# A graph-transformer stack: the first adjacency product in three fp32r passes over halves, and the order of all four engines made anew

**Trace summary.** How to read it: one execution, slowest core, us unless ns; L and a number is a source line. 1 busy time by engine, 2 the same in 40 slices (tenths; PEclk the granted TensorE clock), 3 DMA queues, 4 the chain that set the end, 5 groups by cost and what they waited for, 6 DMA issues and landing times.

```text
span 1589.6 us, 57526 instructions
## 1 busy us (share of the span) xinstructions
PE 1536.7 (97%) x18309; PEld 1424.8 (90%) x18309; DVE 1449.8 (91%) x7634; ACT 1440.5 (91%) x5448; POOL 1115.7 (70%) x1350
## 2 busy tenths in 40 slices
PE   6799999999999999999999999999999999999986
PEld 4689999999999999999999999999999999999885
DVE  6699999999999999999999999999999999999874
ACT  4599999999999999999999999999999999999885
POOL 3477777777777777777777777777677777777753
PEclk8899999999999999999999999999999999999997
DMA  3000000000000000000000000000000000000000
GB/s 111 14 9 22 29 15 26 26 13 26 26 18 21 26 21 18 26 26 13 26 26 13 26 26 13 26 26 13 26 26 13 26 26 13 26 26 9 13 15 28
DMA packets 38645, 37.31 MB, mean 23 GB/s; under 512 B 3264, under 2 KB 38336, under 8 KB 38592
## 3 DMA queue, kind: packets, MB, share of 16 engines
q1 hardware_dynamic: 38592, 36.65, 7.6%
HBM read 19.86 MB, written 16.78 MB: 23 GB/s over the span
## 4 chain that ended last, share of the span: by engine, by line
PE 91%; DVE 3%; ACT 2%; issue 2%; POOL 1%; DMA 0%; POOLq 0%; SPq 0%; DVEq 0%; ACTq 0%
PE GB L419 22%; PE S L405 18%; PE PT L459 14%; PE S L445 8%; PE GB L475 7%; PE S L419 6%; PE GB L405 5%; PE GB L500 4%; PE S L520 3%; PE GB L381 2%; PE S L381 2%; ACT E_a_sb L619 1%; ACT E_c_sb L619 1%; POOL E_a_sb L982 0%; DVE nt_a_sb L782 0%
## 5 line engine op out<-in xcount | busy, mean ns | idle before, releaser
L982 POOL TENSOR_TENSOR E_c_sb<-E_c_sb,rinv_c 128x1024 f32<-128x1024 f32 x128 | 243.1, 1899 | 256.3 <-DVE rinv_c L792 256.3
L619 ACT ACTIVATE E_a_sb<-nt_a_sb,nmax_a 128x128 f32<-128x128 f32 x1024 | 399.5, 408 | 2.3 <-DVE nmax_a L782 2.3
L619 ACT ACTIVATE E_c_sb<-nt_c_sb,nmax_c 128x128 f32<-128x128 f32 x1024 | 400.1, 404 | 0.0
L982 POOL TENSOR_TENSOR E_a_sb<-E_a_sb,rinv_a 128x1024 f32<-128x1024 f32 x128 | 243.2, 1900 | 122.6 <-DVE rinv_a L792 122.6
L782 DVE CUSTOM_DVE_ANT_0 nt_a_sb<-S,bias_a 128x128 f32<-128x128 f32 x1024 | 225.9, 287 | 1.6 <-issue 1.6
L782 DVE CUSTOM_DVE_ANT_0 nt_c_sb<-S,bias_c 128x128 f32<-128x128 f32 x1024 | 221.6, 286 | 0.8 <-issue 0.6
L619 ACT ACTIVATION_READ_ACCUMULATOR E_a_sb<-nt_a_sb,nmax_a 128x1 f32 x1024 | 210.3, 205 | 0.0
L619 ACT ACTIVATION_READ_ACCUMULATOR E_c_sb<-nt_c_sb,nmax_c 128x1 f32 x1024 | 205.4, 201 | 0.0
L630 ACT COPY pT_sba<-PT 128x512 f32<-128x512 f32 x256 | 138.0, 593 | 34.7 <-PE PT L459 34.7
L630 ACT COPY pT_sb<-PT 128x512 f32<-128x512 f32 x256 | 137.6, 595 | 6.0 <-PE PT L459 6.0
L459 PE MATMUL PT<-ident,E_c_sb 128*128 128x128 f32 x1024 | 135.7, 276 | 7.5 <-POOL E_c_sb L982 7.5
(11 more groups left out here) (148 smaller groups left out, 5086.3 us busy)
## 6 DMA issues: line engine op xcount, KB each, us to landing
x<-in_x_dram SPq DMA_DIRECT2D x64, 256.0 KB, 2.7
out_dram<-out_sb SPq DMA_DIRECT2D x64, 256.0 KB, 2.2
whole_wqkv<-in_L_gnn_w_qkv_dram SPq DMA_DIRECT2D x1, 768.0 KB, 7.0
whole_w<-in_L_gnn_weight_dram SPq DMA_DIRECT2D x1, 256.0 KB, 3.0
whole_wp<-in_L_gnn_w_proj_dram SPq DMA_DIRECT2D x1, 256.0 KB, 6.0
whole_wo<-in_L_gnn_Wo_dram SPq DMA_DIRECT2D x1, 256.0 KB, 6.3
whole_wq<-in_L_gnn_Wq_dram SPq DMA_DIRECT2D x1, 256.0 KB, 6.5
whole_wk<-in_L_gnn_Wk_dram SPq DMA_DIRECT2D x1, 256.0 KB, 6.8
```

The source lines that it names most:

```text
L619: last = act.activation(of(E[L], num)[:, u, h, :], of(nt[L], num)[:, u, h, :], ACT.Exp, scale=-1.0, bias=of(nmax[L], num)[:, u, h:h + 1], ...
L982: pool.tensor_tensor(of(E[L], num)[:, u, :, :], of(E[L], num)[:, u, :, :], rinv[L][:, u, :].unsqueeze(2).to_broadcast([P, UNIT_HEADS, N]), ...
```

**Starting point.**

| what | before |
|---|---|
| median of 3 runs | 1591.18 us (1586.94 to 1591.85) |
| the profiled execution | 1591.4 us, span 1589.6 us |
| TensorE busy | 1536.7 us, 97% |
| VectorE busy | 1449.8 us, 91% |
| ScalarE busy | 1440.5 us, 91% |
| GpSimd busy | 1115.7 us, 70% |
| TensorE's share of the chain that ended last | 91% |
| mean granted clock of TensorE | 0.985 of full speed |

**Task.**

```python
def _L0_gnn_ref(x, W1, W2, b):
    A = jnp.einsum('od,bdn->bon', W1, x)
    C = jnp.einsum('od,bdn->bon', W2, x) + b[None, :, None]
    pre = A[:, :, None, :] + (C - A)[:, :, :, None]
    return jnp.max(jax.nn.relu(pre), axis=-1)
...
x = _layernorm(x + _L0_gnn_ref(x, adj, adj, L0_gnn_b), axis=-1)
x = _layernorm(x + _L1_gnn_ref(x, adj, L1_gnn_weight, L1_gnn_bias), axis=-1)
x = _layernorm(x + _L2_gnn_ref(...), axis=-1)   # masked attention, 8 heads, projection, layer norm
x = _layernorm(x + _L3_gnn_ref(...), axis=-1)   # attention, 8 heads, projection
```

**Patch.** The product `A0` of the first layer was one fp32 matmul of `adjT` with the group's `x0`. It becomes three fp32r matmuls over halves: `adjT` is split once, at the start, on ScalarE and VectorE; `x0` is split on GpSimd, in every turn, by two new operations (`x0_upper`, a multiplication by ones, and `x0_lower`, a subtraction). The order of the pieces in the turn is another on all four engines, with other lags; the table of banks is another; the unrolled head has 12 turns in place of 10, and the store belongs to the group of 9 turns ago in place of 8. The orders of ScalarE and VectorE, whose pieces stay the same, are left out below.

```diff
 PERIOD = 2
-HEAD = 10
-LAST_LAG = 8
+HEAD = 12
+LAST_LAG = 9
 S_BANKS = (2, 3, 4, 5)
 COPIES = {"oT": 2, "pT": 2, "v": 2}
 BANK = {
-    "yT": 0, "xT_c": 1, "q_c": 1, "k_c": 2, "proj_c": 0, "v_c": 0,
-    "h1": 1, "A0": 3, "xT_a": 4, "q_a": 4, "k_a": 3, "proj_a": 2,
-    "v_a": 0, "pv_c": 1, "pv_a": 0,
+    "yT": 0, "xT_c": 2, "q_c": 2, "k_c": 3, "proj_c": 1, "v_c": 0,
+    "h1": 1, "A0": 1, "xT_a": 5, "q_a": 3, "k_a": 0, "proj_a": 0,
+    "v_a": 1, "pv_c": 1, "pv_a": 5,
 }
 NAMES = list(BANK)
...
         x0 = sb("x0", [P, 2, PAIR, D])
+        x0h = halves("x0h", [P, 2, PAIR, D])
+        adjTh = halves("adjTh", [P, N])
...
@@ -516,45 +521,48 @@
                     return
                 p = num % 2
                 wait_bank(pe, "A0", g, num)
-                pe.wait_ge(x_loaded[p], (g - p) * 8 + 16)
-                pe.matmul(bank("A0")[:, :], adjT[:, :], x0[:, p, :, :],
-                          start=True, stop=True).then_inc(done["A0"], 1)
+                if num == 0:
+                    pe.wait_ge(s_adjTh, 2)
+                pe.wait_ge(x0l_made, g + 1)
+                for part, (w, x) in enumerate(((0, 0), (1, 0), (0, 1))):
+                    last = pe.matmul(bank("A0")[:, :], adjTh[w][:, :], x0h[x][:, p, :, :],
+                                     start=(part == 0), stop=(part == 2))
+                last.then_inc(done["A0"], 1)
             def body(at):
-                rep = at(0)[1]
-                if rep == 2:
+                values("a", 0, 0, *at(5))
+                values("a", 0, 1, *at(5))
+                values("a", 1, 0, *at(5))
+                values("a", 1, 1, *at(5))
+                values("c", 1, 0, *at(8))
+                values("c", 1, 1, *at(8))
+                queries("a", *at(4))
+                transpose_input("c", *at(6))
+                project_out("c", *at(8))
+                project_out("a", *at(5))
+                scores("a", *at(4))
+                project_v("a", *at(4))
+                turn("c", 0, 1, *at(7))
+                l1_neighbours(*at(2))
+                turn("c", 0, 0, *at(7))
+                l0_product(*at(1))
+                if at(3)[1] == 0:
                     bias_through_projection()
-                turn("c", 0, 0, *at(6))
-                turn("c", 0, 1, *at(6))
-                queries("c", *at(5))
-                project_v("a", *at(3))
-                l0_product(*at(0))
-                transpose_input("a", *at(2))
-                keys("c", *at(5))
-                l1_weight(*at(1))
-                turn("c", 1, 0, *at(6))
-                turn("c", 1, 1, *at(6))
-                scores("c", *at(5))
-                turn("a", 0, 0, *at(3))
-                turn("a", 0, 1, *at(3))
-                project_v("c", *at(5))
-                turn("a", 1, 1, *at(3))
-                turn("a", 1, 0, *at(3))
-                values("a", 0, 0, *at(3))
-                values("a", 0, 1, *at(3))
-                values("c", 0, 0, *at(6))
-                values("c", 0, 1, *at(6))
-                values("a", 1, 0, *at(3))
-                values("a", 1, 1, *at(3))
-                values("c", 1, 0, *at(6))
-                values("c", 1, 1, *at(6))
-                keys("a", *at(2))
-                queries("a", *at(2))
-                project_out("a", *at(3))
-                project_out("c", *at(6))
-                transpose_input("c", *at(4))
-                scores("a", *at(2))
-                l1_neighbours(*at(0))
+                transpose_input("a", *at(3))
+                queries("c", *at(6))
+                keys("c", *at(6))
+                l1_weight(*at(2))
+                turn("c", 1, 0, *at(7))
+                turn("c", 1, 1, *at(7))
+                scores("c", *at(6))
+                project_v("c", *at(6))
+                turn("a", 0, 0, *at(4))
+                turn("a", 0, 1, *at(4))
+                keys("a", *at(3))
+                turn("a", 1, 0, *at(4))
+                turn("a", 1, 1, *at(4))
+                values("c", 0, 0, *at(7))
+                values("c", 0, 1, *at(7))
             engine_program(pe, body, loop_left)
...
+            act.wait_ge(s_adjTc, 1)
+            act.copy(adjTh[0][:, :], adjT[:, :]).then_inc(s_adjTh, 1)
             split_weights(0, 1)
             act.wait_ge(s_b0, 16)
...
@@ -652,40 +662,39 @@
                                    bias=nb0[:, b:b + 1]).then_inc(x1_made, 1)
             def body(at):
-                rep = at(0)[1]
-                if rep == 1:
+                exps("c", 1, 0, *at(7))
+                exps("c", 1, 1, *at(7))
+                drain_v("a", *at(4))
...
@@ -696,6 +705,11 @@
             dve.memset(ones[:, :], 1.0).then_inc(s_ones, 1)
             dve.wait_ge(s_adjT, 1)
             dve.tensor_copy(adjT[:, :], PT[1][:, 0, :]).then_inc(s_adjTc, 1)
+
+            dve.wait_ge(s_adjTh, 1)
+            dve.wait_ge(s_adjTc, 1)
+            dve.tensor_tensor(adjTh[1][:, :], adjT[:, :], adjTh[0][:, :].bitcast(F32),
+                              ALU.subtract).then_inc(s_adjTh, 1)
             def split_weights(first, end):
...
@@ -923,46 +937,45 @@
                 normalise("no", x3[:, p, :, :], h2, g, x3_made)
             def body(at):
-                rep = at(0)[1]
-                lower_half("yT", *at(1))
-                mask("a", 1, *at(3))
...
@@ -982,6 +995,33 @@
                 pool.tensor_tensor(of(E[L], num)[:, u, :, :], of(E[L], num)[:, u, :, :],
                                    rinv[L][:, u, :].unsqueeze(2).to_broadcast([P, UNIT_HEADS, N]),
                                    ALU.mult).then_inc(normed[L], 1)
+
+            def in_rows(tile, p):
+
+                return tile[:, p, :, :].rearrange("p b (c n) -> p (b c) n", n=P)
+
+            def x0_upper(g, num):
+
+                if absent(num):
+                    return
+                p = num % 2
+                if num == 0:
+                    pool.wait_ge(s_ones, 1)
+                pool.wait_ge(x_loaded[p], (g - p) * 8 + 16)
+                if num >= 2:
+                    pool.wait_ge(done["A0"], g - 1)
+                pool.tensor_tensor(in_rows(x0h[0], p), in_rows(x0, p),
+                                   ones[:, :].unsqueeze(1).to_broadcast([P, PAIR * DC, P]),
+                                   ALU.mult).then_inc(x0u_made, 1)
+
+            def x0_lower(g, num):
+
+                if absent(num):
+                    return
+                p = num % 2
+                pool.wait_ge(x0u_made, g + 1)
+                pool.tensor_tensor(x0h[1][:, p, :, :], x0[:, p, :, :], x0h[0][:, p, :, :].bitcast(F32),
+                                   ALU.subtract).then_inc(x0l_made, 1)
             def add_row(dst, src, row):
                 return pool.tensor_tensor(dst, src, row[:, :].unsqueeze(1).to_broadcast([P, PAIR, D]), ALU.add)
@@ -1058,20 +1098,22 @@
                 pool.tensor_tensor(ox[:, :, :], o_sb[:, :, :], x2b[:, p, :, :], ALU.add).then_inc(ox_made, 1)
             def body(at):
-                add_beta(*at(2))
-                power("ni", *at(4))
-                add_b1(*at(1))
-                normalise("c", 1, *at(6))
-                normalise("a", 0, *at(3))
-                normalise("a", 1, *at(3))
-                power("n0", *at(0))
-                power("nc", *at(7))
-                l0_offset(*at(0))
-                add_bo(*at(5))
-                power("n1", *at(1))
-                power("no", *at(4))
-                normalise("c", 0, *at(5))
-                add_o(*at(3))
+                normalise("a", 0, *at(6))
+                l0_offset(*at(3))
+                normalise("a", 1, *at(6))
+                x0_lower(*at(2))
+                power("no", *at(7))
+                power("n1", *at(4))
+                add_bo(*at(8))
+                normalise("c", 0, *at(8))
+                add_o(*at(6))
+                add_beta(*at(5))
+                power("n0", *at(2))
+                x0_upper(*at(1))
+                normalise("c", 1, *at(8))
+                power("ni", *at(6))
+                add_b1(*at(3))
+                power("nc", *at(9))
             engine_program(pool, body)
```

More of the change, by code:

```diff
@@ L172, in gnn_stack_kernel @@
         s_adjTc = sem("adjT_copied")
+        s_adjTh = sem("adjT_halves")
+        x0u_made = sem("x0_upper")
+        x0l_made = sem("x0_lower")
         s_bvwo = sem("bvwo_done")
@@ L654, in body @@
             def body(at):
-                rep = at(0)[1]
-                if rep == 1:
+                exps("c", 1, 0, *at(7))
+                exps("c", 1, 1, *at(7))
+                drain_v("a", *at(4))
+                exps("a", 0, 0, *at(4))
+                upper_half("yT", *at(2))
+                exps("a", 0, 1, *at(4))
+                upper_half("xT_a", *at(3))
+                drain_pT("c", 0, 1, *at(7))
+                drain_pT("c", 0, 0, *at(7))
+                drain_q("c", *at(6))
@@ L657, in body @@
+                exps("a", 1, 0, *at(4))
+                l0_relu(*at(1))
+                exps("a", 1, 1, *at(4))
```

(58 more changed lines are left out.)

**Forecast.** TensorE was taken to bound the kernel through nearly all of it. From 1591.2 us, 11 us saved on the product and 3 us added for filling and the split of adjT gave 1583 us, range 1573 to 1598 us.

**Effect.** Slower: a run takes 6.4% more time than it did.

| | median | ratio to before (95% interval) |
|---|---|---|
| before | 1591.51 us | |
| changed | 1691.88 us (1691.69 to 1694.18) | 1.0638 (1.062 to 1.0655), 6% slower |

I forecast 1583 us, 8 us faster. The changed kernel is 100 us slower.

What follows compares the result with a forecast made beforehand.

Steps and rivals of the forecast that it cites:

- VectorE and ScalarE get nothing new per turn and keep about 1 us of slack: Work of VectorE and ScalarE in each turn: unchanged by the change, with about 1 us to spare.
- The product's term: First product on TensorE: fp32 matmul of 0.86 us becomes three fp32r passes of at most 0.70, about 0.16 a turn saved.
- the 11 us: Total saving on TensorE from the cheaper product over 64 turns, taken from a range of 10 to 13 us.
- the other matmuls only change their places: TensorE's remaining matmuls in the turn: reordered only, with no time added in the sum.
- My strongest way to the slower side: A late normalisation or drain stalls TensorE 0.4 us every turn, giving 1609 us; slower by over 0.3% had chance 0.16.
- the 23.5 that I had forecast: Length of one turn in the changed kernel, 23.5 us, against 23.70 before.
- off the path as long as the new order puts them in its idle time: GpSimd's two 128x512 operations, some 1.29 us each, fill idle time: 17.5 us a turn become 20.0 of 23.5.
- the very gap that I named: One idle gap in GpSimd's turn, 2.95 us long, cited as room for the two new operations.
- The filling term: Pipeline filling and emptying: 3 us added for the further turn of distance and the split of adjT.

**Why the prediction was wrong.**

**Main cause of the measured time: VectorE's code is fetched again in each of the 26 repetitions of the loop.** The forecast had no term for it. VectorE's loop of 297 instructions begins at instruction 1087 of its program in place of 901, since the unrolled head grew from 10 turns to 12. Each jump back then costs VectorE about 3.5 us with no work (87.6 us in 25 places), with five instruction packets of 8 KB, and every second turn lasts 27.6 us in place of 23.7. With 41 idle memsets ahead of the loop, and all else kept, the changed kernel took 1607.7 us in place of 1691.9. With 58 such memsets the kernel before, which had nothing of the change, took 1688.9 us in place of 1591.4 (one run). With 128 of them the changed kernel stayed slow, 1700.8 us (one run). So 84 of the 100 us are this.

The mechanism behind it is argued, not shown: 297 instructions lie in three or in four blocks of 128, and the three kernels whose loop begins at remainder 63 (by 128, in the built program) are the ones that fetch. Taken as they stand, these remainders would put the fetching loops in three blocks and the kernel with 41 memsets in four. Only if 25 to 64 further instructions stand ahead of the built program do just those three have a loop across four blocks; that number was not measured. Three blocks and the one that is fetched ahead seem to stay held, four and one do not, which would also give the five packets in a repetition. The Trainium skill, "Runtime: NRT & Kernel Launch", section "Instruction fetch mechanics", says that a taken branch to code outside the held window forces a fetch before execution goes on: by that rule the traces agree, at 3.5 us a jump. It gives blocks of 16 KiB, 256 instructions. This trace has 8 KB packets on the queue that grew (from 25 to 155 packets) and 16 KB (0.54 MB / 33) on the other, and a shift by 128 kept the kernel slow, which fits blocks of 128; the measurement decides. The Trainium skill, "Advanced Engine Details and Errata", section "ISA Cache", states 32 KB in all outside TensorE, in lines of 16 KB; with the 8 KB of these packets that would be, by estimate, four blocks.

**The step "VectorE and ScalarE get nothing new per turn and keep about 1 us of slack" failed.** It is true of their work and says nothing of their code. With VectorE at 189.41 of 200 us busy, 1 us of slack a turn stood against 3.5 us of standing still in every second one, and all of it reached the end: such a turn, 27.6 us, is 3.9 us longer.

**The product's term was right in size on TensorE, and with the splits worth next to nothing in the total.** I had said 0.86 us would become at most 0.70; it became 0.69. But the 11 us need TensorE to set the pace, and in the new order's loop it does not: it has 56% of the chain that ended last, where before it had 91%. With the loop's place mended, the new order took 1607.7 us with three passes and the splits, and 1609.1 us with the fp32 product and no splits. Where TensorE did set the pace, in the unrolled turns ahead of the loop (busy in all of 130 to 200 us in both kernels), the change of product paid, its splits included: 23.46 us a turn against 23.80.

**The step "the other matmuls only change their places" failed.** The new order itself costs 16 us, a mean turn of 23.99 us in place of 23.67 (TensorE 197.86 of 200 us busy, 199.28 before), and with the fp32 product back and no splits 24.06 us.

**My strongest way to the slower side named a late piece in every turn, 1609 us, and GpSimd's load first.** As the cause of the 100 us it is refuted. As to the rest it was near in size: 23.99 us a turn is 0.5 over the 23.5 that I had forecast, for my 0.4. GpSimd's added load is not needed for it: with the splits and the three passes both taken out, the same loss stayed. Which piece of the new order sets its turn stays open. VectorE's pair of normalisations falls on GpSimd's addition and takes 1.8 us for 0.74, but doubling how often that happens, in a run that also had the dearer fp32 product back, moved the turn by only 0.08 us, and the run that took it away moved 1.28 us of GpSimd's work into a full stretch and came to 1639.9 us.

**GpSimd's two operations at 1.29 us "off the path as long as the new order puts them in its idle time" was right in their price, 1.28 and 1.29 us, and failed for the very gap that I named.** What they cost in the new order no run shows alone. The gap of 2.95 us that I pointed at, ahead of GpSimd's normalisation of c0, is a bad place for them. With both splits there and the old order kept, the kernel took 1715.9 us, since VectorE's pair of normalisations took 2.64 us in place of 0.74 in every turn, and the turn 25.6 us in place of 23.7; by estimate 17 us of that loss are of a lower granted clock.

**The filling term was small and harmless.** I took 3 us for one turn more of distance. With the loop mended, the 13th product starts at 248.4 us (before: 246.9), and from the last product to the end it takes 134 us (before: 136): about nothing.

**What to carry to other kernels.**

When a change moves the count of instructions ahead of a hardware loop, look for instruction packets in the middle of the run before you judge the change: here 41 idle instructions saved 84 us, while the new order, lags and product together cost 16. An engine's idle gap is free only if no other engine uses it: see what its neighbour runs in that gap. A cheaper operation on the fullest engine pays only as long as that engine is what the turn waits for, so mend what delays it first.

**What the hardware showed that I had not expected.**

- Where a loop begins in the program can cost 6% of the time. Same work, same order, 58 memsets ahead: 1591.4 to 1688.9 us.
- VectorE's normalisation (tensor and scalars, 128x256 fp32, in and out of SBUF) stands while GpSimd works on 128x512 fp32: 0.74 us a pair alone, 1.8 beside one operation of 1.29 us, 2.64 beside two. The Trainium skill, "SBUF — State Buffer", section "SBUF: two separate sides", states that GpSimd and certain VectorE instructions (those in a 2-port mode, or with two inputs in SBUF) share one pair of ports as an exclusive lock, which the first to start keeps for its whole instruction. The times agree with a lock: VectorE's instruction ends 0.15 us after GpSimd's does (the pair beside two, 719.52 against 719.37 us). That the first to start keeps it, they do not show: in the turn with one operation VectorE stands at 715.06 us and GpSimd at 715.14, and VectorE was the one that waited.
- In the unrolled turns ahead of the loop the changed kernel, with its loop's place mended, repeats every 23.5 us, as TensorE's work would have it; inside the loop the same turns take 23.75 and 24.2 us. The timeline of TensorE in that kernel, first in the head and then in the loop:

```profile
153.88 0.48 PE L529 MATMUL GB<-x0h_upper,adjTh_upper 128*128 128x512 f32 x1
...
177.33 0.47 PE L529 MATMUL GB<-x0h_upper,adjTh_upper 128*128 128x512 f32 x1
...
200.80 0.48 PE L529 MATMUL GB<-x0h_upper,adjTh_upper 128*128 128x512 f32 x1
...
728.40 0.47 PE L529 MATMUL GB<-x0h_upper,adjTh_upper 128*128 128x512 f32 x1
...
752.15 0.48 PE L529 MATMUL GB<-x0h_upper,adjTh_upper 128*128 128x512 f32 x1
...
776.38 0.47 PE L529 MATMUL GB<-x0h_upper,adjTh_upper 128*128 128x512 f32 x1
```

So what this kernel loses, it loses in the loop; why the loop's turns are longer was not tried. It is not in the loop alone that the order matters: with the fp32 product and no splits the new order has 23.80 us ahead of the loop and 24.06 in it, where the kernel before has 23.5 to 23.6 and 23.67. The collision on VectorE differs too: in these turns ahead of the loop the pair takes 0.70 us with the three passes and 1.67 us with the fp32 product.
